# Windowed attention: side work placed in other steps, and queries evacuated by ScalarE alone

## The edit

Two things change. The tables that place side work in steps get other step numbers, and the queries' heads 2 and 3 are evacuated by ScalarE, behind heads 0 and 1, where VectorE did it; VectorE's code for it, its semaphore and the waits on that semaphore go.

```diff
@@ -153,16 +153,16 @@
         BESIDE[u].append((kind, ahead, g, n))
 
 
-place("aggregate", 1, 0, [5])
-place("transpose", 1, 0, [8, 10, 14, 15, 15, 17, 19, 21, 22, 23])
-place("project", 0, 1, [0, 0, 1, 2, 3, 3, 4, 5, 6, 6, 7, 8, 9])
-place("project", 0, 2, [9, 9, 10, 11, 12, 12, 13, 14, 16, 17, 20, 21, 22])
-place("project", 1, 0, [23, 25, 25, 26, 27, 28, 29, 30, 30, 30, 30, 32, 32])
-place("out", -1, 0, [5, 18, 18, 19, 24, 26, 27, 31])
-place("spread", 1, 0, [1, 1, 2, 2, 2, 2, 3, 4, 4, 4])
-place("normalise", 1, 0, [7, 8, 10, 10, 10, 11, 11, 11, 11, 11])
-INVERSE_AT = 6
-RESIDUAL = {23: (0, 0), 24: (0, 1), 25: (0, 2), 26: (0, 3), 2: (-1, 4), 3: (-1, 5), 4: (-1, 6), 5: (-1, 7)}
+place("aggregate", 1, 0, [6])
+place("transpose", 1, 0, [9, 9, 11, 11, 14, 16, 18, 19, 22, 23])
+place("project", 0, 1, [0, 0, 1, 2, 3, 3, 4, 5, 5, 6, 6, 7, 7])
+place("project", 0, 2, [7, 8, 10, 12, 13, 13, 14, 15, 15, 16, 17, 20, 22])
+place("project", 1, 0, [24, 25, 26, 26, 26, 27, 28, 28, 29, 29, 31, 32, 32])
+place("out", -1, 0, [10, 18, 19, 21, 23, 25, 27, 30])
+place("spread", 1, 0, [1, 1, 2, 2, 2, 2, 2, 2, 4, 5])
+place("normalise", 1, 0, [8, 8, 8, 9, 9, 9, 11, 11, 11, 13])
+INVERSE_AT = 7
+RESIDUAL = {25: (0, 0), 26: (0, 1), 27: (0, 2), 28: (0, 3), 1: (-1, 4), 2: (-1, 5), 3: (-1, 6), 4: (-1, 7)}
 LEAD = NU
 BANKED = ("out", "project", "transpose")
 ORDER = [(u, n) for u in range(NU) for n, w in enumerate(BESIDE[u]) if w[0] in BANKED]
@@ -242,7 +242,7 @@
         xin_loaded, xr_loaded = sem("xin"), [sem(f"xr{h}") for h in range(2)]
         stats1, aggr1, var1_eps, rstd1_ready, xh_ready = sem("bn1"), sem("ag1"), sem("var1"), sem("rstd1"), sem("xh")
         xhT_done, xnT_ready = sem("lnT"), sem("xnt")
-        proj_done, q_plain, q_ready, q_heads, v_ready, kb_ready = sem("proj"), sem("qstd"), sem("qev"), sem("qevd"), sem("vev"), sem("kb")
+        proj_done, q_plain, q_ready, v_ready, kb_ready = sem("proj"), sem("qstd"), sem("qev"), sem("vev"), sem("kb")
         k0_ready, k1_ready = sem("kev0"), sem("kev1")
         rows_ready, rows_low, columns_act, columns_dve = sem("relr"), sem("relrl"), sem("relca"), sem("relcd")
         unit_ready = sem("unit")
@@ -461,7 +461,7 @@
                 for dst, part in piece_in_image(src, qstd, h):
                     last = nc.scalar.activation(dst, part, ACT.Identity, bias=qkb[:, g:g + 1])
                 last.then_inc(q_plain, 1)
-                for head in range(GH // 2):
+                for head in range(GH):
                     rows = slice(head * HD, (head + 1) * HD)
                     at = 64 * (head % 2)
                     last = nc.scalar.activation(qaug[at:at + HD, g, head // 2, first:first + size], src[rows, :],
@@ -541,17 +541,7 @@
 
             def out_of_projection(i, g, n, bank):
                 kind, h = TASKS[n][0], int(TASKS[n][1])
-                if kind == "k" and h == 0:
-                    return
-                if kind == "q":
-                    dve.wait_ge(q_plain, (i * NG + g) * 3 + h + 1)
-                    first, size = PIECES[h]
-                    for head in range(GH // 2, GH):
-                        rows = slice(head * HD, (head + 1) * HD)
-                        at = 64 * (head % 2)
-                        last = nc.vector.tensor_scalar(qaug[at:at + HD, g, head // 2, first:first + size],
-                                                       ps[rows, bank, 0:size], qkb[rows, g:g + 1], None, ALU.add)
-                    last.then_inc(q_heads, 1)
+                if kind == "q" or (kind == "k" and h == 0):
                     return
                 if kind == "h":
                     dve.wait_ge(rows_ready, (i * NG + g) * 2 + h + 1)
@@ -743,7 +733,6 @@
                     pe.wait_ge(xnT_ready, i * NTL + k + 1)
                 elif TASKS[k][0] == "q":
                     pe.wait_ge(q_ready, (i * NG + g) * 3 + int(TASKS[k][1]) + 1)
-                    pe.wait_ge(q_heads, (i * NG + g) * 3 + int(TASKS[k][1]) + 1)
                 elif TASKS[k][0] == "k":
                     pe.wait_ge(k1_ready if TASKS[k] == "k1" else k0_ready, i * NG + g + 1)
                 elif TASKS[k][0] == "h":
@@ -761,7 +750,6 @@
 
                     group = (2 * j + q // NU) * NG + g
                     pe.wait_ge(q_ready, (group + 1) * 3)
-                    pe.wait_ge(q_heads, (group + 1) * 3)
                     pe.wait_ge(k0_ready, group + 1)
                     pe.wait_ge(k1_ready, group + 1)
                     pe.wait_ge(columns_act, (group + 1) * 2)
@@ -844,7 +832,6 @@
                     pe.wait_ge(unit_ready, 1)
                 if n in (8, 9, 10):
                     pe.wait_ge(q_ready, n - 7)
-                    pe.wait_ge(q_heads, n - 7)
                 if n == 11:
                     pe.wait_ge(k0_ready, 1)
                 if n == 12:
```

## The computation

```python
xn = _layer_norm(x, norm1_w, norm1_b)
win = windows(pad(xn))                        # Bn windows of N = 196 tokens
qkv = win.reshape(Bn, N, D) @ qkv_w + qkv_b   # then split in q, k, v by heads
attn = jnp.einsum('bqc,bkc->bqk', q * scale, k)
rel_h = jnp.einsum('bhwc,hkc->bhwk', r_q, Rh)
rel_w = jnp.einsum('bhwc,wkc->bhwk', r_q, Rw)
attn = softmax(attn + rel_h[..., None] + rel_w[..., None, :])
out = jnp.einsum('bqk,bkc->bqc', attn, v)
x = shortcut + unwindow(out) @ proj_w + proj_b
```

## Where the time went without the edit

| | before |
|---|---|
| time, median of 3 | 2984.2 us (2982.47 to 2997.97) |
| profiled execution: its time / its span | 3002.94 / 3000.8 us |
| granted TensorE clock, mean | 0.962 |
| TensorE matmul busy | 2771.1 us (92%) |
| TensorE weight load busy | 2142.4 us (71%) |
| VectorE busy | 1525.1 us (51%) |
| ScalarE busy | 1376.6 us (46%) |
| GpSimd busy | 693.2 us (23%) |

### Profiler output for the unedited kernel

One profiled execution on the slowest core, in us unless ns is written; L12 is line 12 of the kernel. 1 busy time (PEld: TensorE's weight loads), 2 busy tenths in 40 slices (PEclk: granted clock), 3 DMA queues, 4 the chain that ended last, 5 costly groups with the idle time before them and its releaser, 6 DMA issues. The chain is left out here.

```text
span 3000.8 us, 54415 instructions
## 1 busy us (share of the span) xinstructions
PE 2771.1 (92%) x20252; PEld 2142.4 (71%) x20252; DVE 1525.1 (51%) x3375; ACT 1376.6 (46%) x4123; POOL 693.2 (23%) x668
## 2 busy tenths in 40 slices
PE   4989999999999999999978999999999987999996
PEld 3666666666666666667647888898888975766773
DVE  4667667667675776756644333333333323333335
ACT  3555555555555555555525443433434423444440
POOL 1223233233333333333232111121111110111110
PEclk9889999899998999989988999999999998999998
DMA  4000010100101001000022111011111115663337
GB/s 137 1 16 8 1 44 22 35 31 2 43 22 41 25 1 44 22 22 22 6 97 67 49 37 57 32 42 52 34 45 47 40 47 145 154 156 92 92 89 275
DMA packets 100411, 164.71 MB, mean 55 GB/s; under 512 B 16085, under 2 KB 93781, under 8 KB 98885
## 3 DMA queue, kind: packets, MB, share of 16 engines
q1 hardware_dynamic: 78760, 132.62, 15.2%
q10 hardware_dynamic: 21472, 29.67, 2.8%
HBM read 98.55 MB, written 63.70 MB: 54 GB/s over the span
## 5 line engine op out<-in xcount | busy, mean ns | idle before, releaser
L413 ACT ACTIVATE prob<-ps,nmax 98x196 f32<-98x196 f32 (+2 forms) x1056 | 433.4, 423 | 573.9 <-DVE nmax L503 573.4
L384 POOL TENSOR_TENSOR prob<-prob,rinv 98x784 f32<-98x784 f32 (+2 forms) x264 | 394.3, 1494 | 1036.1 <-DVE rinv L509 1035.9
L712 PE MATMUL ps<-xT,wqkv 128*128 128x392 f32 (+2 forms) x720 | 292.0, 550 | 27.7 <-ACT xT L424 24.9
L781 PE MATMUL ps<-kaug,qaug 64*98 64x196 f32 (+2 forms) x2496 | 242.8, 347 | 54.8 <-DVE attnT L540 38.8
L1076 ACT ACTIVATE p_hid<-psp,p_fc1b 128x512 f32<-128x512 f32 x192 | 132.5, 690 | 338.1 <-PE psp L1171 218.9
L1169 PE MATMUL psp<-p_w_hi,p_hid_hi 128*128 128x384 f32 x768 | 266.5, 347 | 0.0
L503 DVE TENSOR_REDUCE nmax<-ps 98x4 f32<-98x784 f32 (+2 forms) x264 | 255.1, 967 | 20.1 <-PE ps L781 9.0
L781 PEld LDWEIGHTS ps<-kaug,qaug 64*98 64x98 f32 (+2 forms) x2496 | 148.7, 148 | 159.7 <-issue 141.0
L1170 PE MATMUL psp<-p_w_lo,p_hid_hi 128*128 128x384 f32 x768 | 259.0, 337 | 0.0
L1171 PE MATMUL psp<-p_w_hi,p_hid_lo 128*128 128x384 f32 x768 | 258.8, 337 | 0.0
L1144 DVE TENSOR_TENSOR p_hid_lo<-p_hid,p_hid_hi 128x512 fp32r<-128x512 f32 x192 | 132.9, 692 | 238.8 <-ACT p_hid_hi L1080 238.8
(11 more groups left out here) (151 smaller groups left out, 4873.8 us busy)
## 6 DMA issues: line engine op xcount, KB each, us to landing
ztm<-z SPq DMA_DIRECT2D x68, 192.0 KB, 3.6
y<-yo ACTq DMA_DIRECT2D x17, 768.0 KB, 3.4
xr<-in_x SPq DMA_DIRECT2D x16, 768.0 KB, 4.6
x<-xr SPq DMA_DIRECT2D x16, 768.0 KB, 3.8
p_xt<-x SPq DMA_DIRECT2D x64, 192.0 KB, 3.0
x<-p_xt SPq DMA_DIRECT2D x64, 192.0 KB, 2.3
z<-p_zt SPq DMA_DIRECT2D x64, 192.0 KB, 1.9
xres<-x SPq DMA_DIRECT2D x8, 1536.0 KB, 13.1
```

What stands on the lines that cost most here:

```text
L384: nc.gpsimd.tensor_tensor(pr, pr, rinv[0:nq, q % 3, :].unsqueeze(2).to_broadcast([nq, GH, KEYS]), ALU.mult).then_inc(prob_ready, 1)
L413: last = nc.scalar.activation(prob[0:nq, q % 3, head, :], ps[0:nq, 2 * (q % 2) + head % 2, (head // 2) * KEYS:(head // 2 + 1) * KEYS], ACT ...
L712: last = nc.tensor.matmul(ps[:, bank, 0:size], wqkv[:, c, base:base + P], xT[:, parity, c, first:first + size], start=(c == 0), stop=(c == ...
L781: last = nc.tensor.matmul(ps[SECOND * s:SECOND * s + tokens(n), 2 * (q % 2) + head % 2, (head // 2) * KEYS:(head // 2 + 1) * KEYS], qaug[h ...
```

## Forecast, written ahead of the run

The prediction took TensorE to bound the attention, the only stage touched. It put 35 us of idle time saved against 15 us for ScalarE's longer evacuations: 2984.2 - 20 = 2964 us, between 2942 and 2996.

## Measured

The edit saved 2.4% of the run time.

The kernel after takes 2919.6 us (median of 4, 2914.9 to 2920.7) where the kernel before takes 2983.3 us (2980.8 to 2998.0): 64 us saved by the medians. The ratio on record is 0.9763, 95% interval 0.9738 to 0.9789, or 63 to 78 us. The forecast was 2964 us, 2942 to 2996.

A forecast was written before the change was run, and what follows sets the result against it.

The forecast's parts named there:

- its idle time of about 9.7 us in 200: Attention: TensorE's work stays as it is, so only its idle time can shrink, some 68 us over roughly 1,400 us.
- three waits: TensorE in attention, 400 to 1400 us: waits of 21.5, 15.1 and 8.1 us, of which 25 us were taken as saved.
- The scores' wait for the attended output: Attention scores waiting for the output that VectorE copies: 14 of 21.5 us taken as saved in 1,000.
- The projections' wait for the normalised input: Projections waiting for normalised input from ScalarE: 7 of 15.1 us taken as saved in 1,000.
- The wait for the key evacuation: Value projection waiting for VectorE's second key evacuation to free a bank: 4 of 8.1 us taken as saved.
- earlier transposes: The other placement puts the transposes earlier and the first projection one step later; no size of its own.
- it is VectorE that is released: VectorE loses 79.1 us standing, 42.0 and 15.0 working, at two query heads; without these its copies come earlier.
- ScalarE's longer evacuation: ScalarE takes the two heads, about 76 us; banks come free later, charged 0.2 us for each of 72 pieces, 15 us.
- The sum: Attention: 35 us of waits saved in 1,400, less 15 us for ScalarE, gives 20 us saved.
- The strongest way to the other side: Half of ScalarE's 76 us reaches TensorE through delayed exponentials, places save only 10: 3012 us; slower had chance 0.21.

## Looking back

### Why the prediction was wrong

The change made the kernel 64 us faster (2983.3 to 2919.6 us, ratio 0.9763), where 20 us were forecast. The main cause is the placement, which removes idle time of TensorE: new step numbers alone saved 49 us (2941.4 against 2990.7 us), the moved evacuation alone 20 us (2970.3 against 2990.7). TensorE's idle time over the profiled executions is 229.7 us before, 202.7 with the new step numbers alone, 217.1 with the moved evacuation alone, and 182.7 with both. Of the placement, one number carries about half: with the next image's first query projection one step behind the last transpose that it needs, and nothing else changed, the kernel before took 2963.6 us, 27 us less (17 to 34 by the interval); with that number put back, the kernel after gave some 24 to 30 us of its gain back.

- That TensorE bounds the attention and the change can only act on its idle time of about 9.7 us in 200: right for the waits; it left out that the work behind an idle spot can run at the half clock (28 matmuls took 6.24 us in place of 3.34). TensorE's idle time in 1,000 us of attention fell from 50.6 to 20.6 us.
- That three waits make up most of it: right. How much of them would go was the first step that failed. Expected were 25 of 44.7 us in 1,000; measured were 37.8. The scores' wait for the attended output fell from 21.5 to 5.0 us (16.5 gone, 14 expected). The projections' wait for the normalised input fell from 15.1 to 1.9 (13.2 gone, 7 expected). The wait for the key evacuation fell from 8.1 to nothing (4 expected). The last two are orders in the schedule: a task in the same step as the one that it needs, or in a bank that another engine has just begun to empty. Such a wait can go as a whole once there is a step between them. Halving it was a guess, where the timeline of one image would have shown that each came from one spot that the new tables undo. Nor do earlier transposes undo the second wait, as the prediction had it: the last one stands in step 23 in both tables, and moving the projection alone brought that wait to 1.9 us.
- That it is VectorE that is released, from its standing behind ScalarE's plain copy and from its work: right for the scores' wait, but that is the smaller part of the gain. With the new step numbers alone that wait stayed (24.3 us in 1,000); with the evacuation moved alone it fell from 21.5 to 3.9 us, but the gain was 20 us, as a wait of 10.0 us for ScalarE came in its place. With VectorE left standing behind the plain copy (151.5 us in 1,000) and only its work taken, the scores' wait was 10.3 us: the work weighs more than the standing. That kernel took 2963.4 against 2997.4 us, but at a higher granted clock (0.972 to 0.976, with VectorE free 0.963 to 0.967), so that its time does not say what the standing costs. The Trainium skill, "PSUM — Partial Sum Buffer", section "PSUM bank collisions raise a hardware error", says that two engines may not read the same bank and partitions at once, which gives a reason for VectorE's standing in the kernel before; no run here shows it, and a kernel in which VectorE does not wait there was not tried.
- That ScalarE's longer evacuation gives back some 15 us, 0.2 us at each of 72 pieces: near in size, but not in this way. In the kernel after, TensorE waits for a bank that ScalarE is emptying at one spot in an image, up to 1.3 us long: 6.4 us in 1,000, 9.5 us over the attention. With the old step numbers it was 10.0 us in 1,000 at one spot of 2.0 us.
- The sum had 35 - 15 = 20 us of idle time for this. Over the whole attention the three waits fell from 77.1 to 22.3 us, 54.8 us less; with 9.5 us given back that makes 45 us, near the 47.0 us of idle time that the two traces show saved.
- The term that was missing altogether is the clock, although the prediction itself named a granted clock of 0.95 for one of the two stretches of 200 us that it read. In the kernel before, after a 2.3 us wait, the clock was at the half level for nearly 14 us, and 28 matmuls took 6.24 us that take 3.34 us at the full level. Span x (1 - mean clock) was 114 us before and 82 us after, so that by this estimate 32 us of the 83.6 us between the two profiled executions came from it. The profiled execution of before was a long one; executions near its median time lost 89 to 98 us in this way, so that of the 64 us the clock makes some 8 to 17.
- The strongest way to the other side (ScalarE delays the exponentials, 3012 us): did not happen. The product's waits for the exponentials came to 2.6 us in 1,000. A slower outcome was near all the same, by another way: with the new tables for the second and third group of heads alone, the rest left as it was, the kernel took 3094.6 against 2997.4 us.

What stays open: which of the other new places saved the remaining 22 us or so of the placement (49 less 27), and why the same wait is followed by a fall of the clock in some images, or in one kernel, and not in others.

### What to carry to other kernels

When a tuned schedule is bounded by TensorE, list its idle spots in one period of the timeline and ask of each whether the change takes away the dependency that makes it: a wait between two tasks of one step can go whole, not by a share. Price a spot by its wait and by the granted clock of the stretch behind it, which here nearly doubled the worth of the spot in step 23 (about 15 us of waiting, 27 us saved, 17 to 34 by the interval). And do not credit one part of a new schedule by itself: the same tables can cost 97 us among the old neighbours.

### What the runs showed of the hardware that was not expected

A wait of TensorE of about 2.3 us in an otherwise full stretch can be followed by the half clock: a mean of 0.51 over the 14 us from 901 to 915 us of the trace before, a loss of 6.9 us by estimate, while one image earlier, behind a wait of the same 2.30 us, the clock stayed full. In two kernels with ScalarE evacuating all four query heads, which differ only in whether VectorE waits for ScalarE's plain copy, the same six matmuls behind a wait of 2.0 us took 2.77 us in one and 1.48 us in the other.

The executions of the kernel before spread over 29 us (2976.7 to 3005.8 in 16), those of the kernel after over 6 us (2914.9 to 2920.7 in 4). The clock accounts for the spread: the shortest of the 16 ran at a mean clock of 0.970 and the longest at 0.960, so that span x (1 - mean clock) is 89 and 120 us, and what is left of the span differs by 2 us between these two and by at most 9 us among all 16. What sets the clock in an execution was not shown.
